# A one-core decoder layer: second half of the first batch's v, the first group's stack and the late weight loads are placed anew, and the last rows are stored in two pieces

## The diff under test

v's third and fourth row blocks of the first batch are placed at slots 0 and 5, behind the first score (4 matmuls a slot, in PSUM banks 0 and 1). The first group's rotation is put in another order on VectorE, with two PSUM banks that the attention does not use yet as buffers, so that both adds come ahead of the split of the second group's weights. The first quarter of q's and k's stack (r = 0) is copied from SBUF to SBUF beside the store, and no longer read back from DRAM. The rotation of the second group's k waits 6 slots more and its split 4 slots more, and the second stack comes 2 slots later. The loads of the output weights and of group 3's weights come at slot 5, behind the second stack, and their splits at 17 to 24; the bias product `b` goes from slot 11 to slot 15; the x loads and splits are shifted by up to 4 slots. At the end two parts of the last-but-one pair of hidden blocks move from between the last products to behind the first four tiles, and the last tile's normalisation and store are cut into two halves of 256 columns.

```diff
-SPLIT_W = {(1, 0): (-22, -20), (2, 0): (-8, -8)}
-SPLIT_LATE = {(3, 0): 8, ("o", 0): 10, ("o", 1): 12, ("o", 2): 14, ("o", 3): 17}
-LOAD_X = (10, 11, 28, 29)
-SPLIT_X = (27, 28, 34, 35)
+SPLIT_W = {(1, 0): (-22, -20), (2, 0): (-11, -11), (3, 0): (17, 17)}
+SPLIT_LATE = {("o", 0): 18, ("o", 1): 20, ("o", 2): 22, ("o", 3): 24}
+LOAD_X = (10, 11, 30, 32)
+SPLIT_X = (29, 31, 34, 36)
...
-    out.append((("b", 0), 11, (1, 1, 1, 1)))
+    out.append((("b", 0), 15, (1, 1, 1, 1)))
...
+            if b or s < 2:
+                out.append((("v", ST * b + s), TILES * G * b - 21 + (0, 4, 16, 20)[s], (3, 3, 3, 3)))
...
+    chain += [(("v", 2), 0, (4, 4, 4), 0), (("v", 3), 5, (4, 4, 4), 1)]
...
+def turned(n, u, k):
+    late = (6 if k < SPLIT_QK else 4) if (n, u) == (1, 1) else 0
+    return ENDS["qk"[u], n] + k + late
...
         def store(n, u, lo):
+            if n == 0:
+                sp.wait_ge((qkhi_done, qklo_done)[lo], u + 1)
+                for j in range(4):
+                    if lo == (j // 2 if u == 0 else j % 2):
+                        head = raw[0:D, u, :] if lo else qk_hi[0:D, u, :].bitcast(F32)
+                        sp.dma_start((qs0, ks0)[u][D * j:D * j + D, 0, :].bitcast(F32), head).then_inc((first_q, first_k)[u][0], 16)
...
-                if t == TILES * n - 13:
+                if t == TILES * n - (11 if n == 1 else 13):
...
-            if t == -12:
+            if t == 5:
+                load_w("o")
                 load_w(3)
-                load_w("o")
...
+            if t == ENDS["k", 0] + ROTATE:
+                swap(0, 0)
+                times_sin(0, 0)
+                swap(0, 1)
+                first_add(0)
+                times_sin(0, 1)
+                first_add(1)
...
-        parts_ready(c - 1, 1)
-        pe.wait_ge(part_added, 2 * ST * (c - 1) + ST - 1)
-        part(c - 1, 1, 0, tail_bank(ST), True, False)
         product(h, "p5")
         product(h, "p4")
-        pe.wait_ge(part_added, 2 * ST * (c - 1) + ST)
-        part(c - 1, 1, 1, tail_bank(ST + 1), True, False)
         product(h, "p3")
+        parts_ready(c - 1, 1)
...
+        pe.wait_ge(part_added, 2 * ST * (c - 1) + ST)
         for s in range(ST):
+            if s < 2:
+                part(c - 1, 1, s, tail_bank(ST + s), True, False)
+            if s == 0:
+                parts_ready(c, 1)
             part(c, 1, s, tail_bank(ST + s), False, True).then_inc(tile_full, 1)
...
-        dve.tensor_scalar(xb[B - 1][:, s, :], xb[B - 1][:, s, :], mv2[1][:, at, 0:1], rstd2[1][:, at, :],
-                          ALU.subtract, ALU.mult).then_inc(ln_done[1], 1)
+        for cols in (slice(0, 2 * P), slice(2 * P, E)):
+            dve.tensor_scalar(xb[B - 1][:, s, cols], xb[B - 1][:, s, cols], mv2[1][:, at, 0:1], rstd2[1][:, at, :],
+                              ALU.subtract, ALU.mult).then_inc(ln_done[1], 1)
```

More of the change, by code:

```diff
@@ L101, in pj_bank @@
 def pj_bank(key, start):
-    return {"q": 0, "k": 1, "r": 1, "b": 0}.get(key[0], start % TILES // 12)
+    return {"q": 0, "k": 1, "r": 1, "b": 1}.get(key[0], start % TILES // 12)
 def in_bank(n):
@@ L117, in units @@
         out.append((("r", n), TILES * n + RECIPS, (4,)))
-    out.append((("b", 0), 11, (1, 1, 1, 1)))
+    out.append((("b", 0), 15, (1, 1, 1, 1)))
     for b in range(B):
         for s in range(ST):
-            out.append((("v", ST * b + s), TILES * G * b - 21 + (0, 4, 16, 20)[s], (3, 3, 3, 3)))
+            if b or s < 2:
+                out.append((("v", ST * b + s), TILES * G * b - 21 + (0, 4, 16, 20)[s], (3, 3, 3, 3)))
             out.append((("o", ST * b + s), TILES * G * b + (75, 79, 91, 95)[s], (3, 3, 3, 3)))
@@ L276, in program @@
     stacked = [sem(f"stacked{u}") for u in range(2)]
-    first_q, first_k = sem("first_q"), [sem(f"first_k{r}") for r in range(4)]
+    first_q, first_k = [sem(f"first_q{r}") for r in range(2)], [sem(f"first_k{r}") for r in range(4)]
     v_done = sem("v_done")
@@ L473, in first_stack @@
                 sp.wait_ge(stored[u], 32)
-                for r in range(1 if u == 0 else 4):
+                for r in range(1, 2 if u == 0 else 4):
                     for j in range(4):
@@ L477, in first_stack @@
                         if u == 0:
-                            sp.dma_start(qs0[D * j:D * j + D, :, :].bitcast(F32),
-                                         scratch[rows:rows + P, :].rearrange("(r d) s -> d r s", d=D)).then_inc(first_q, 16)
+                            sp.dma_start(qs0[D * j:D * j + D, 1:4, :].bitcast(F32),
+                                         scratch[rows + D:rows + P, :].rearrange("(r d) s -> d r s", d=D)).then_inc(first_q[1], 16)
                         else:
@@ L497, in _ @@
                 for u in range(2):
-                    if t == ENDS["qk"[u], n] + SPLIT_QK:
+                    if t == turned(n, u, SPLIT_QK):
                         store(n, u, 0)
-                    if t == ENDS["qk"[u], n] + SPLIT_QK + 1:
+                    if t == turned(n, u, SPLIT_QK + 1):
                         store(n, u, 1)
-                if t == TILES * n - 13:
+                if t == TILES * n - (11 if n == 1 else 13):
                     if n:
@@ L542, in _ @@
             sp.dma_start(out[b * P:(b + 1) * P, s * E:(s + 1) * E], xb[b][:, s, :]).then_inc(out_done, 16)
-        sp.wait_ge(ln_done[1], 1)
-        sp.dma_start(out[(B - 1) * P:B * P, (ST - 1) * E:ST * E], xb[B - 1][:, ST - 1, :]).then_inc(out_done, 16)
-        sp.wait_ge(out_done, 16 * (2 + 2 * ST))
+        for n in range(2):
+            sp.wait_ge(ln_done[1], n + 1)
+            cols = slice(2 * n * P, 2 * (n + 1) * P)
+            sp.dma_start(out[(B - 1) * P:B * P, (ST - 1) * E + 2 * n * P:(ST - 1) * E + 2 * (n + 1) * P],
+                         xb[B - 1][:, ST - 1, cols]).then_inc(out_done, 16)
+        sp.wait_ge(out_done, 16 * (3 + 2 * ST))
     @block.tensor
@@ L664, in scores @@
             if n == 0 and t % ST == 0:
-                if t == 0:
-                    pe.wait_ge(first_q, 64)
+                if r < 2:
+                    pe.wait_ge(first_q[r], 64)
                 pe.wait_ge(first_k[r], 64)
@@ L847, in _ @@
             part(c, 0, s, tail_bank(s)).then_inc(tile_full, 1)
-        parts_ready(c, 1)
+        pe.wait_ge(part_added, 2 * ST * (c - 1) + ST)
         for s in range(ST):
+            if s < 2:
+                part(c - 1, 1, s, tail_bank(ST + s), True, False)
+            if s == 0:
+                parts_ready(c, 1)
             part(c, 1, s, tail_bank(ST + s), False, True).then_inc(tile_full, 1)
@@ L882, in project @@
                 u = "qk".index(kind)
+                if n == 1:
+                    act.wait_ge((first_q, first_k)[u][0], 64)
                 if n:
@@ L1128, in first_add @@
             dve.wait_ge(sin_done, u + 1)
-            dve.tensor_tensor(raw[:, u, :], raw[:, u, :], swp[:], ALU.add).then_inc(rot_done, 1)
+            dve.tensor_tensor(raw[:, u, :], raw[:, u, :], swapped(0, u), ALU.add).then_inc(rot_done, 1)
         def split_x(k):
@@ L1136, in swapped @@
         def swapped(n, u):
-            return over[PLACE["qk"[u], n][0]] if in_bank(n) else swp[:]
+            return over[PLACE["qk"[u], n][0]] if n else (pa, pb)[u][:]
         def swap(n, u):
             dve.wait_ge(raw_done[u], n + 1)
-            if not in_bank(n) and n + u:
-                dve.wait_ge(rot_done, 2 * n + u)
             dve.stream_shuffle(swapped(n, u), raw[:, u, :], SWAP).then_inc(swap_done, 1)
         def times_sin(n, u):
-            if in_bank(n):
+            if n:
                 dve.wait_ge(rot_done, 2 * n + u)
             dve.wait_ge(swap_done, 2 * n + u + 1)
-            dve.tensor_tensor(swp[:], swapped(n, u), sin[:], ALU.mult).then_inc(sin_done, 1)
+            dve.tensor_tensor(swp[:] if n else swapped(0, u), swapped(n, u), sin[:], ALU.mult).then_inc(sin_done, 1)
         def row_max(t):
@@ L1406, in _ @@
                 for u in range(2):
-                    if t == ENDS["qk"[u], n] + ROTATE:
+                    if n and t == turned(n, u, ROTATE):
                         swap(n, u)
-                    if t == ENDS["qk"[u], n] + ROTATE + 1:
+                    if n and t == turned(n, u, ROTATE + 1):
                         times_sin(n, u)
-                    if n == 0 and t == ENDS["qk"[u], n] + ADD:
-                        first_add(u)
+            if t == ENDS["k", 0] + ROTATE:
[5 more added lines that the diff above has]
+                first_add(1)
+            for n in range(GROUPS):
                 if t == (TILES * n + NORMALIZE if n < GROUPS - 1 else hop(("r", n), 0) + 3):
@@ L1422, in _ @@
                     split_w(n)
-            if t == -7:
+            if t == 4:
                 spread_bias()
@@ L1634, in _ @@
                 for u in range(2):
-                    if t == ENDS["qk"[u], n] + ROTATE:
+                    if t == turned(n, u, ROTATE):
                         times_cos(n, u)
-                    if n and t == ENDS["qk"[u], n] + ADD:
```

(3 more changed lines are left out.)

## What the kernel has to compute

```python
# x: (4, 512, 512); 16 heads of 32; context (4, 512, 256); hidden 2048
def attn(x):
    q = rope(x @ Wq + bq); k = rope(x @ Wk + bk); v = x @ Wv + bv
    p = softmax(causal(q @ k.T / sqrt(32)))
    return (p @ v) @ Wo + bo
def xattn(x, c):
    e = softmax((c @ Wq.T + bq) @ (c @ Wk.T + bk).T)
    return x @ e.T            # over the sequence, per feature row
def ffn(x):
    return (silu(x @ w_gate.T) * (x @ w_up.T)) @ w_down.T
x = layernorm(x + attn(x)); x = layernorm(x + xattn(x, ctx)); x = layernorm(x + ffn(x))
```

## The kernel as it stood

| | |
|---|---|
| median of 3 runs | 979.93 us (978.96 to 980.32) |
| the profiled execution | 980.25 us, span 978.5 us |
| PE busy | 935.2 us (96%) |
| DVE, ACT, POOL busy | 726.6, 513.1, 598.0 us |
| granted TensorE clock, mean | 0.989 of full |

### Profiler output for the unedited kernel

How to read it: one execution, slowest core, us unless ns; L and a number is a source line. 1 busy time by engine, 2 the same in 40 slices (tenths; PEclk the granted TensorE clock), 3 DMA queues, 4 the chain that set the end, 5 groups by cost and what they waited for, 6 DMA issues and landing times.

```text
span 978.5 us, 16194 instructions
## 1 busy us (share of the span) xinstructions
PE 935.2 (96%) x5272; PEld 760.8 (78%) x5272; DVE 726.6 (74%) x1588; ACT 513.1 (52%) x1150; POOL 598.0 (61%) x645
## 2 busy tenths in 40 slices
PE   7888999999999978998999999999999999999997
PEld 5666887888788766887878888888878888888885
DVE  5566778768877876679777777777877877767767
ACT  4576777777777776656244443343533263333333
POOL 2466745845774545457567775667846776665644
PEclk9997999999999999999999999999999999999999
DMA  6885665966666790012202111011112123111102
GB/s 217 246 206 151 193 164 157 260 164 166 193 193 176 199 286 2 23 44 108 65 0 65 43 54 65 33 65 65 32 33 66 33 108 108 35 63 65 33 33 87
DMA packets 40739, 105.20 MB, mean 108 GB/s; under 512 B 4944, under 2 KB 5072, under 8 KB 38608
## 3 DMA queue, kind: packets, MB, share of 16 engines
q1 hardware_dynamic: 40656, 104.16, 36.3%
HBM read 78.98 MB, written 25.17 MB: 106 GB/s over the span
## 4 chain that ended last, share of the span: by engine, by line
PE 73%; DVE 8%; ACT 7%; POOL 6%; issue 4%; DMA 2%; SPq 0%; POOLq 0%; DVEq 0%; ACTq 0%
PE pd L708 26%; PE pj L656 13%; PE pj L708 10%; PE pg L708 5%; PE pu L708 5%; PE pv L699 4%; PE ps L671 3%; PE pa L684 2%; PE pb L684 2%; ACT prob L898 2%; POOL raw L1457 1%; POOL raw L1462 1%; DMA qk_scratch<-raw 1%; ACT e L942 1%; POOL raw L1466 1%
## 5 line engine op out<-in xcount | busy, mean ns | idle before, releaser
L898 ACT ACTIVATE prob<-prob,nmax 128x512 f32<-128x512 f32 (+3 forms) x256 | 143.8, 562 | 75.8 <-DVE nmax L1162 74.9
L1162 DVE CUSTOM_DVE_ANT_0 prob<-ps,mask 128x512 f32<-128x512 f32 (+3 forms) x256 | 124.1, 487 | 78.0 <-PE ps L671 72.4
L671 PE MATMUL ps<-ks,qs 128*128 128x256 f32 (+2 forms) x256 | 105.9, 415 | 6.8 <-DVE nmax L1162 5.0
L1624 POOL TENSOR_TENSOR g_lo<-gated,g_hi 128x512 fp32r<-128x512 f32 x32 | 49.5, 1548 | 95.3 <-ACT g_hi L1002 95.3
L1457 POOL TENSOR_TENSOR raw<-raw,cos 128x512 f32<-128x512 f32 x32 | 42.4, 1324 | 99.2 <-DVE pj L1144 82.9
L1295 DVE TENSOR_TENSOR xb<-pd,xb 128x512 f32<-128x512 f32 x116 | 79.4, 685 | 27.2 <-PE pd L708 27.2
L1617 POOL TENSOR_TENSOR wop_lo<-wsum,wop_hi 128x512 fp32r<-128x512 f32 x64 | 81.7, 1301 | 1.3 <-ACT wop_hi L987 1.3
L1002 ACT CAST g_hi<-gated 128x512 fp32r<-128x512 f32 x32 | 19.9, 622 | 112.2 <-DVE gated L1355 112.2
L708 PE MATMUL pd<-dn_hi,g_hi 128*128 128x512 f32 x244 | 75.4, 390 | 2.4 <-POOL g_lo L1624 1.1
L708 PE MATMUL pd<-dn_lo,g_hi 128*128 128x512 f32 x244 | 75.1, 389 | 0.0
L708 PE MATMUL pd<-dn_hi,g_lo 128*128 128x512 f32 x244 | 75.1, 389 | 0.0
(11 more groups left out here) (525 smaller groups left out, 2818.0 us busy)
## 6 DMA issues: line engine op xcount, KB each, us to landing
f_raw<-in_w_ffn SPq DMA_DIRECT2D x32, 768.0 KB, 4.2
qs<-qk_scratch SPq DMA_DIRECT2D x64, 256.0 KB, 4.6
ks<-qk_scratch SPq DMA_DIRECT2D x60, 256.0 KB, 7.3
qk_scratch<-qk_hi SPq DMA_DIRECT2D x32, 256.0 KB, 2.0
qk_scratch<-raw SPq DMA_DIRECT2D x32, 256.0 KB, 2.2
res<-in_x SPq DMA_DIRECT2D x4, 1024.0 KB, 5.0
x_scratch<-res SPq DMA_DIRECT2D x4, 1024.0 KB, 5.4
xb<-x_scratch SPq DMA_DIRECT2D x4, 1024.0 KB, 5.8
```

Of the source, the lines that this page charges most:

```text
L671: pe.matmul(ps[:, t % 2, 0:w], qs[n % 2][:, r, s * P:(s + 1) * P], ks[n % 2][:, r, 0:w], start=True, stop=True).then_inc(s_done, 1)
L898: act.activation(prob[:, t % PROBS, 0:w], prob[:, t % PROBS, 0:w], ACT.Exp, bias=nmax[:, n % 2, i:i + 1], scale=-1.0, accum_out=rsum[:, n ...
L1162: dve.tensor_tensor_reduce(prob[:, t % PROBS, 0:w], ps[:, t % 2, 0:w], mask[:, S - w:S], -D ** -0.5, 3e38, ALU.add, ALU.min, accum_out=nma ...
L1624: pool.tensor_tensor(lo, (gated, gated_b)[b][:], hi.bitcast(F32), ALU.subtract).then_inc((glo_done, glo_b_done)[b], 1)
```

## Timing with the edit

The edit hardly moved the run time (-0.26%).

The changed kernel takes 977.84 us (median of 13 runs, 976.41 to 978.80) against 980.16 us before (13 runs); the ratio is 0.9974 with a 95% interval of 0.9963 to 0.9984. That is 2.3 us faster, where 6.5 were forecast. The profiled execution took 976.60 us, 1.2 us under the median, with a span of 974.8 us, 3.7 us shorter than the one before.

What follows compares the result with a forecast made beforehand. TensorE was taken to bound the kernel almost everywhere except around the first scores. Front 4.4, tail 1.0 and clock 1.1 summed to 6.5 us saved, giving 973.4 us, range 968.5 to 977.5.

Steps and rivals of the forecast that it cites:

- 1 us for new waits: Front: 1 us charged for the second group's q behind its weights' later split, and for the output weights the bias product needs.
- An early first score: Before the first score: 6.2 us, of which 3.5 us of v's matmuls move behind it and 2.7 us of waiting should go.
- the front: First groups: 2.7 + 2.3 + 0.4 of small waits - 1.0 for new waits, about 4.4 us saved.
- The second group's q: In the front: q waits behind its weights' later split, part of the 1 us charged for new waits.
- The 2.34 us wait for a late maximum: Group 0, ahead of 46.87: VectorE sat behind a shuffle awaiting a store; should go with the loads behind the second stack.
- The second group's stack: Ahead of the second group's first score: the 0.88 us wait may stay, as that group's k is rotated later.
- The clock: Between 75 and 85: if fuller slots prevent the fall, up to 4 us more are saved; 1.1 us counted.
- The strongest way to the other side: Groups 0 and 1: stack 1 and late weights too late, new waits of 5 us or more, clock falls longer; 982 us.
- The tail: End of kernel: moving two parts back removes VectorE's queue of tiles, about 0.9 us; halving the last store about 0.1 us.
- halving the store: End of kernel: cutting the last store in two gives about 0.1 us.

## Afterwards

### Why the prediction was wrong: the late weights' load gave back what the early stack won

**The main cause.** The first attention score came 8 us earlier, and the bias product (the output bias, four matmuls that need the output weights) then stood waiting for the load of the output weights. The change issues that load behind the second group's stack, at 40.04; it took 10.7 us, behind 2 MB of the stack (q and k read back for that group) and beside group 3's weights and x, and TensorE sat idle for 4.65 us until 50.84. The granted clock then was 0.50 of full between 50 and 55, that is 1.2 GHz instead of 2.4, and the product's first matmul took 2.04 us instead of 1.02. By the fifth score of the second group the lead had fallen from 8.0 to 0.4 us; 3.5 us of that fall are matmuls of v that the change had moved there. With these four matmuls reading a table already loaded, and nothing else changed, the kernel took 970.3 us instead of 977.8, 7.5 us less by the medians and 5.5 by the profiled spans. In those traces 5.0 us are located here: the product starts 4.6 us earlier, the work behind it up to that fifth score takes 1.6 us less at the full clock, and 1.2 us go to a wait for the second group's stack that the longer wait had covered. The Trainium skill, in "TensorE: Matmul & The Clock Gate", section "Part 1: The HAM clock gate", puts it that "the default state is throttled, and activity releases the throttle" and that the clock has two levels; the trace agrees, with 1.00 from 40 to 45, ahead of the wait, 0.50 from 50 to 55, at its end, and 0.99 from 55 to 60, once TensorE was at work again.

**The step that failed** is the term "1 us for new waits", which named this very wait (the output weights, which the bias product needs soon after their load) and priced it at a fraction. In the trace before this load took 7.7 us from issue at 35.69, and landed at 43.4, 5.0 us ahead of the product's start at 48.36; after, TensorE was ready for the product at 46.2 (2.2 us earlier, in spite of its 4 slots more), and the load, issued 4.4 us later and 3.0 us longer on its way, landed at 50.7. The charge took no account of the user moving earlier and its load later at once. It was 1 us for all new waits, and this one cost 5.0.

**An early first score: right, and larger.** Forecast were 6.2 us less up to the first score, 3.5 of them work that only moves. Without the wait for the output weights the front kept a lead of 5.4 us at group 3, as much as the 4.4 us forecast for the front with its charge of 1.0 added back. The first score came at 25.75 instead of 33.70, with 0.2 us of waiting for its stack. The second group's q lost 0.3 us to its weights' split, less than was charged.

**The 2.34 us wait for a late maximum goes: right.** It came from a store that took 8.06 us behind the two weight loads. With the loads behind the stack a store took 2.4 us, and only two short waits for a maximum, 0.78 and 0.47 us, came ahead of the bias product. But the loads have no free place among those tried: with the output weights alone put back ahead of the second group's stores a store took 6.73 us, TensorE waited 4.61 us for what hangs on it, and the kernel took 976.6 us (0.9957 of before, 0.9938 to 0.9976, an interval that overlaps that of the changed kernel); with both loads put back the wait was 5.84 us and the time 978.7 us. The Trainium skill, in "DMA: Bandwidth & Descriptors", section "Queues, rings and completion order", says that each DMA engine takes the descriptors of a ring in ring order; the trace agrees, since the same store takes 2.4 or 6.7 us by whether 1 MB was issued 0.9 us ahead of it or not.

**The second group's stack: right.** It was to wait as before; it waited 1.23 us where the bias product did not hide it.

**The clock: wrong.** 1.1 us were counted for the chance that fuller slots keep the clock up between 75 and 85. It fell there again, some 5 us later and for an estimated 3.4 us instead of 10.2, but it also fell for 6.8 us at 48 to 55 (estimates from the granted clock in windows of 5 us), so that TensorE spent as long at half clock as before.

**The strongest way to the other side: half of it came.** It was that the second group's stack and the late weights land too late, with new waits of 5 us or more and a time of 982 us. The late weights did land too late, with a wait of 4.65 us; the stack did not, and the x slots gave 2.2 us the other way.

**Left out: the x slots.** The prediction did not price the shift of the x loads and splits by one to three slots, and by the medians this alone gives more than the whole diff. Put alone into the kernel before, it gave 975.4 us, 4.5 less (ratio 0.9955, 0.9942 to 0.9969), since two splits of x no longer sit ahead of the rotation's add on GpSimd, and the clock, 0.50 of full from 80 to 85 us before, was 0.95 there. Group 2 went from 23.75 to 20.76 us, groups 6 and 10 from 22.4 to 21.1; in group 6 a wait of TensorE of 1.16 us behind the same two splits is gone. In the changed kernel groups 6 and 10 keep 1.4 and 0.8 us of it; group 2 takes 23.94 us. There the output weights' splits had moved to slots 18 to 24, and the last one takes GpSimd 1.27 us shortly ahead of the rotation's add and the first x split, for which TensorE waits 1.15 us. With this one split 14 slots later the wait was gone and group 2 took 22.77 us, 1.2 us less. Most of what was still missing went to a late load of the fourth x block, for which ScalarE waited 2.75 us, and to a wait of 0.73 us for the exponentials. That kernel took 974.6 us, 3.3 us less than the changed one, but its trace is no longer ahead at group 3 (101.38 against 101.33), so how much of the 3.3 us belongs to the split is open.

**The tail: right in size.** From TensorE's last matmul to the end it takes 6.3 us instead of 7.1, and as much with the reordering alone and the store whole (6.2), so that the 0.1 us forecast for halving the store does not show. Timed alone the reordering gave 979.5 us against 979.8, a ratio of 0.9995 (0.9986 to 1.0003), too little to be told from no change.

**The sum.** Forecast were 4.4 us in front, 1.0 in the tail and 1.1 for the clock. In the trace it is 0.6 up to group 6, 2.2 from the x slots in groups 6 and 10, and 0.9 in the tail, 3.7 of span; the medians differ by 2.3. The median came out 0.3 us above the upper end of the range. The direction was right, but in good part by luck: of the 3.7 us of span, 2.2 come from the x slots, a term that the prediction did not have, and they made up for over half of the 4.0 us that the wait had taken beyond its charge.

### What to carry to other kernels

When a change makes a stage start earlier, list for each of its users when the data are issued and how long that load took in the trace: a user that moves 8 us ahead while its load moves behind another transfer turns the gain into a wait. In a busy queue a large load may have no free place. Here, put ahead of small stores it delayed them, and put behind the stack it delayed its own user; what is left to try is to move the user, or to load less. In a diff with many shifted slots, look at each engine's order around each one; here the one that looked like a side effect gave 4.5 us alone, where the whole gave 2.3.

### What was not expected of the hardware

A wait of 4.65 us cost more than its length: the clock fell to half during it, and the matmuls of the bias product, which take float32 operands unsplit and 1.02 us each at the full clock, were the first to run at it. The clock cost 1.6 us on top of the wait.

The clock also differs between executions where the program doesn't. The kernel with the x slots alone has the same program as the kernel before up to slot 27, and yet TensorE's mean clock from 35 to 40 us was 0.55 of full in its trace and 1.00 in the one before; this cost no time by the second group, whose first score starts at 56.88 in both. The time of the kernel with the output weights early spread from 971.4 to 979.2 us over seven runs, and its fastest run had a mean granted clock of 0.996, its slowest 0.987. In the changed kernel the three runs at 0.992 took 976.4 to 977.6 us and the four at 0.987 took 977.6 to 978.8. So a difference of 1 or 2 us between two single traces may be the clock's and not the edit's.
